# Order of work in two stages and added bursts of matmuls in an eight-stage transformer kernel

## The chip, the cores and the metric

The kernel runs on one core of a Trainium2 chip. The metric is the device time of one execution in microseconds; lower is better. Before the change three runs took 1298.83 to 1298.93 us, with a median of 1298.92.

## The reference

The kernel computes four transformer layers on `x` (8 batches of 100 tokens, 256 features, float32). Each layer is a cross-attention and a feed-forward part, each behind a layer norm and added to `x`. The context has 8 x 361 rows of 256 features.

```python
x = x + sim_xattn(_layernorm(x), ctx)            # L0: similarity attention
x = x + gated_experts(_layernorm(x))             # L0: 8 experts, weights from distances
x = x + xattn64(_layernorm(x), ctx)              # L1: 16 heads of 64, layer norm at its end
x = x + ternary_ffn(_layernorm(x))               # L1: ternary weights, conv of 3 taps, silu
x = x + xattn16(ctx, ctx, _layernorm(x), mask)   # L2: 16 heads of 16, masked softmax
x = x + moe(_layernorm(x), top=2)                # L2: 9 experts of 704, two per token
x = x + xattn16_sigmoid(_layernorm(x), ctx)      # L3: 16 heads of 16, sigmoid
x = x + moe(_layernorm(x), top=1)                # L3: 8 experts of 704, one per token
```

The expert weights of the first feed-forward part come from distances; the roots of these are what the change divides up:

```python
residuals = norm(x[:, None, :] - proj)           # (tokens, 8): one root for each token and expert
rw = softmax(-residuals)
fw = rw * (top-2 mask & (rw > 1/8));  w = fw / fw.sum()
out = x @ Wp.T + bp + sum_e w[e] * (x @ We[e].T + be[e])
```

The 64-wide attention, which is the longest stage, is the plain one:

```python
scores = einsum('bqhd,bkhd->bhqk', q, k) / 8     # 100 x 361 for each batch and head
out = softmax(scores) @ v;  out @ Wo + bo + residual, then a layer norm
```

## The kernel before, in words

The program has eight stages, one function each, in the order of the reference. A stage is one block with a program for each engine, written out by hand: TensorE (`pe`) has the matmuls and the transposes, VectorE (`dve`) and ScalarE (`act`) the rest, GpSimd (`pool`) powers and smaller work, SyncE (`sp`) starts the transfers. The engines meet in semaphores that count, and at a barrier at the end of each block. PSUM has eight banks of 128 x 512 float32 (`ps[0]` to `ps[7]`). The class `Norm` does a layer norm in pieces for each batch: statistics on VectorE, `power` on GpSimd (L199), `finish` (L205) on the engine that it is given, `turn` (L211, two transposes on TensorE) and `columns` (the copy out, L217).

`gated_experts` (L688): batch after batch TensorE projects the tokens, and `lengths(b)` sums the squared projections to squared distances, for four batches (GB) in one bank. For each group of four, `squared` (VectorE) makes distances, GpSimd takes the roots with one power over 100 x 32 (L729), `nearest` subtracts from the nearest, ScalarE makes exponentials and `shares` makes weights. Behind the last batch TensorE runs the expert matmuls of batch 0 (L780), and then a matmul for the flag of the reference's `any`. The stage ends with the norm of the next one, whose `finish` ran on GpSimd.

`head64_attention` (L943): a batch has 8 pairs of heads (PB), the stage has 64 pairs (PAIRS). In iteration p TensorE issues `scores(p + 1)` (L1092), the first half of the transposes of pair p - 1 (`turn`, L1100), a key projection of the next batch, the other half, a value projection of the next batch, `attend(p - 2)` (L1117), and, once for each batch, `project` (L1127). Scores have four banks of their own. Everything else takes turns in the four others, in the order of a list of names that the function writes ahead (`names`, `order`); `free_at` holds for each name which count of which semaphore frees its bank. Scores of pair p wait until the exponentials of pair p - 2 are done. VectorE reduces each pair's scores to a negative maximum (L1179), copies values, and normalises the exponentials (L1188); ScalarE makes the exponentials (L1302) and copies the transposes out (L1309). The last batch has no next batch, so TensorE has no projections of keys and values among its pairs there.

`ternary_ffn` (L1354) starts with transposes of the norm and projections with ternary weights (L1427 adds the bias as a bf16 matmul of 512 columns, L1431 multiplies) and ends with the norm of the next stage. `head16_softmax` (L1590) and `head16_sigmoid` (L1937) start with a query projection and scores; the first takes four heads at a time, the second does values on GpSimd. `routed_ffn` (L2142) is called twice, with two experts for each token and with one: router logits (L2309), ranks on VectorE, counts by matmuls, gathering of rows by DMA, and then tiles of 128 rows of one expert, with 44 matmuls for the gate and up part (L2357) and 12 for the down part (L2394). With two experts FRONT is 5, and TensorE also does projections of the next stage's context in between; with one FRONT is 0.

The program before has no matmul whose result is not read.

Of the kernel before, what the change touches and what calls it, by code (L numbers as in the profile page):

```python
# [144 lines left out]
def batches(body):  # L145

    for b in range(NB):
        body(b, b % 2, b // 2, b + 1 < NB)

# [538 lines left out]
def gated_experts(core, io):  # L688
# [7 lines left out]
    with Stage(core) as st:  # L696
# [16 lines left out]
        with st.block() as block:  # L713
# [8 lines left out]
            @block.gpsimd  # L722
            def _(pool):
                pool.memset(V2[:, :, :], 0.0).then_inc(v2_zeroed.sem, 1)
                st.clear(pool)
                for g in range(2):
                    group = slice(g * GB, (g + 1) * GB)
                    pool.wait_ge(d2_ready.sem, g + 1)
                    pool.tensor_tensor(R[:, group, :], R[:, group, :],  # L729
                                       core.half[:, 0:GB * E].rearrange("s (b e) -> s b e", e=E),  # L730
                                       ALU.pow).then_inc(root_ready.sem, 1)
                for b in range(NB):
                    norm.power(pool, b)
                    norm.finish(pool, b)

            @block.tensor
            def _(pe):
# [28 lines left out]
                def lengths(b):  # L766
                    pe.wait_ge(yv_ready.sem, b + 1)
                    for q in range(4):
                        at = (b % GB) * E + 2 * q
                        ins = pe.matmul(ps[4 + b // GB][0:S, at:at + 2], YV[b % 2][:, q, :], core.halves[:, :], start=True,  # L770
# [55 lines left out]
            def _(dve):  # L826
# [19 lines left out]
                def squared(g):  # L846
                    r = R[:, g * GB:(g + 1) * GB, :]
                    dve.wait_ge(r_psum.sem, GB * (g + 1))
                    dve.wait_ge(xx_ready.sem, GB * (g + 1))
                    chain.step(dve.tensor_tensor(r, ps[4 + g][0:S, 0:GB * E].rearrange("s (b e) -> s b e", e=E),  # L850
                                                 wide(xx[:, g * GB:(g + 1) * GB], E), ALU.add))
                    dve.tensor_scalar(r, r, 0.0, None, ALU.max).then_inc(d2_ready.sem, 1)

                def nearest(g):
                    group = slice(g * GB, (g + 1) * GB)
                    dve.wait_ge(root_ready.sem, g + 1)
# [37 lines left out]
                for b in range(NB):  # L894
                    product(b)
                    if b == GB + 1:
                        squared(0)
                    if b == GB + 2:
                        nearest(0)
                shares(0)  # L900
                squared(1)
# [9 lines left out]
                for b in range(NB):  # L911
                    add(b)

            @block.scalar
            def _(act):
# [8 lines left out]

                for b in range(NB):
# [4 lines left out]
                for g in range(2):  # L930
                    group = slice(g * GB, (g + 1) * GB)
                    act.wait_ge(e_in.sem, g + 1)
                    act.activation(RW[:, group, :], R[:, group, :], ACT.Exp).then_inc(e_ready.sem, 1)
# [9 lines left out]
def head64_attention(core, io):  # L943
# [8 lines left out]
    with Stage(core) as st:  # L952
# [25 lines left out]
        for p in range(PAIRS + 4):  # L978
# [8 lines left out]
            names += [("o", b - 1)] if p >= PB and m == 3 else []  # L987
        order, free_at, act_n, dve_n = {}, [], 0, 0
        for name in names:
            order[name] = len(free_at)  # L990
            if name[0] in "qkt":
# [35 lines left out]
        with st.block() as block:  # L1027
# [26 lines left out]
            def _(pe):  # L1054
# [84 lines left out]
                for p in range(PAIRS + 4):  # L1139
# [214 lines left out]
def ternary_ffn(core, io):  # L1354
# [8 lines left out]
    with Stage(core) as st:  # L1363
# [18 lines left out]
        with st.block() as block:  # L1382
# [17 lines left out]
            def _(pe):  # L1400
# [50 lines left out]

                turn(0)
# [7 lines left out]
                for i in range(NB + 3):  # L1460
# [129 lines left out]
def head16_softmax(core, io):  # L1590
# [7 lines left out]
    with Stage(core) as st:  # L1598
# [66 lines left out]
        with st.block() as block:  # L1665
# [39 lines left out]
            def _(pe):  # L1705
# [1058 lines left out]
```

## Time and profile before

| | |
|---|---|
| runs | 1298.83 to 1298.93 us, median 1298.92 us |
| profiled execution, its own time | 1306.33 us |
| span of its profile | 1304.3 us |
| mean granted TensorE clock | 0.916 of full |
| TensorE (PE) busy | 1184.2 us, 91% |
| its weight loads (PEld) | 871.6 us, 67% |
| VectorE (DVE) | 592.0 us, 45% |
| ScalarE (ACT) | 460.5 us, 35% |
| GpSimd (POOL) | 220.0 us, 17% |

The times of the profile are of one execution, from the start of its span. "Busy" counts instructions that work, not waits; busy PE is not PE at its peak. The granted clock is what the chip allows TensorE, as a share of 2.4 GHz: 1.00 is 2.4 GHz and 0.50 is 1.2 GHz. In stretches a number in between is a mean over time at the one and time at the other.

### The profile page before, as it was taken

The numbers are of one execution on the slowest core, as the hardware profiler recorded it, in microseconds if no ns is written. First come the engines' busy times: TensorE is split into PE (matmuls) and PEld (weight loads), VectorE is DVE, ScalarE is ACT, GpSimd is POOL, SyncE is SP. The second block draws the span as 40 slices with busy tenths as digits, with TensorE's granted clock in tenths as the row PEclk, the third lists the DMA queues.
The fourth block names the chain that finished last, engine by engine and source line by source line (L and its number), as shares of the span: only waits on it lengthen the run. The fifth ranks groups of instructions, "written<-read, shape, count | busy, mean of one in ns | idle before, by whom it ended". The sixth has DMA issues, their size and how long they took to land. (4 is left out here: it accounts for less than half of the span.)

```text
span 1304.3 us, 23389 instructions
## 1 busy us (share of the span) xinstructions
PE 1184.2 (91%) x8739; PEld 871.6 (67%) x8739; DVE 592.0 (45%) x1776; ACT 460.5 (35%) x1314; POOL 220.0 (17%) x296
## 2 busy tenths in 40 slices
PE   5989898999999999986998999799999979976998
PEld 3878344455555555555985777568999956656997
DVE  3543651455655665553664688542222252342222
ACT  1211002353344346431224689622222235621221
POOL 2132224000000000000121122102222225311221
PEclk8988899999999999965995699989999987977999
DMA  8414000000000000000003133058989510038991
GB/s 235 138 73 162 1 1 23 12 13 12 2 12 12 1 13 2 1 1 17 1 1 94 40 80 87 22 215 348 334 313 322 183 59 2 2 116 352 318 333 61
DMA packets 30912, 130.84 MB, mean 100 GB/s; under 512 B 5457, under 2 KB 10713, under 8 KB 25233
## 3 DMA queue, kind: packets, MB, share of 16 engines
q1 hardware_dynamic: 26994, 118.34, 25.9%
q0 software_dynamic: 3808, 11.01, 3.0%
q8 instruction: 71, 1.16, 0.4%
q14 instruction: 39, 0.32, 0.1%
HBM read 122.30 MB, written 7.05 MB: 99 GB/s over the span
## 5 line engine op out<-in xcount | busy, mean ns | idle before, releaser
L2357 PEld LDWEIGHTS psum<-XT,gu 128*128 128x128 f32 x1540 | 180.0, 195 | 3.4 <-issue 1.8
L2357 PE MATMUL psum<-XT,gu 128*128 128x128 f32 x1540 | 180.5, 278 | 1.2 <-ACT XT L2562 1.2
L1302 ACT ACTIVATE A<-psum,neg_max 100x361 f32<-100x361 f32 x128 | 72.0, 563 | 192.7 <-DVE neg_max L1179 192.7
L2516 DVE TENSOR_TENSOR H<-G,psum 128x256 f32<-128x256 f32 x70 | 29.5, 421 | 183.5 <-ACT G L2574 183.5
L2394 PE MATMUL psum<-wd,H 128*128 128x256 f32 x420 | 96.5, 380 | 0.0
L1100 PEld LDWEIGHTS psum<-ident,A 100*121 100x121 f32 x384 | 57.5, 197 | 49.9 <-DVE A L1188 28.5
L1079 PE MATMUL psum<-Wv,ctT 128*121 128x512 f32 x192 | 90.3, 597 | 0.0
L2574 ACT ACTIVATE G<-psum 128x256 f32<-128x256 f32 x70 | 26.8, 383 | 175.9 <-PE psum L2357 175.9
L1071 PE MATMUL psum<-ctT,Wk 128*128 128x361 f32 x256 | 88.6, 473 | 0.0
L1172 DVE COPY V<-psum 121x512 f32<-121x512 f32 x48 | 33.2, 692 | 112.4 <-PE psum L1079 112.3
L199 POOL TENSOR_TENSOR norm_rstd<-norm_mv,minus_half 100x1 f32<-100x1 f32 x56 | 32.1, 572 | 308.1 <-DVE norm_mv L192 305.3
L2394 PEld LDWEIGHTS psum<-wd,H 128*128 128x128 f32 x420 | 77.2, 191 | 8.9
L1737 PEld LDWEIGHTS psum<-ident,A 100*121 100x121 f32 x384 | 57.3, 212 | 29.1 <-ACT A L1902 19.7
L1737 PE MATMUL psum<-ident,A 100*121 100x100 f32 x384 | 72.2, 316 | 4.3 <-ACT A L1902 4.3
L1902 ACT ACTIVATE A<-A,neg_top 100x361 f32<-100x361 f32 x128 | 74.8, 588 | 0.0
L1827 DVE CUSTOM_DVE_ANT_0 A<-psum,mask 100x361 f32<-100x361 f32 x128 | 62.9, 530 | 16.9 <-PE psum L1729 15.3
L1100 PE MATMUL psum<-ident,A 100*121 100x100 f32 x384 | 68.1, 293 | 1.4 <-DVE A L1188 1.4
L1092 PE MATMUL psum<-Kt,Q 64*100 64x361 f32 x256 | 57.0, 523 | 11.0 <-ACT A L1302 10.7
L1117 PEld LDWEIGHTS psum<-AT,V 121*64 121x64 f32 x768 | 38.1, 147 | 38.0 <-ACT AT L1309 26.4
L217 ACT ACTIVATE NT<-psum 128x200 f32<-128x200 f32 x56 | 18.5, 337 | 122.7 <-PE psum L211 122.6
L1050 POOL TENSOR_TENSOR rstd<-mv,minus_half 100x1 f32<-100x1 f32 x8 | 4.4, 550 | 333.3 <-DVE mv L174 333.3
L780 PE MATMUL psum<-We,NT 128*100 128x512 f32 x128 | 60.1, 625 | 0.0
(345 smaller groups left out, 2110.9 us busy)
## 6 DMA issues: line engine op xcount, KB each, us to landing
gu<-in_gu SPq DMA_DIRECT2D x35, 1408.0 KB, 8.7
wd<-in_down SPq DMA_DIRECT2D x35, 768.0 KB, 7.6
ctT<-in_ctT SPq DMA_DIRECT2D x24, 363.0 KB, 3.6
V<-in_ctv SPq DMA_DIRECT2D x8, 726.0 KB
ctk<-in_ctk SPq DMA_DIRECT2D x8, 363.0 KB
gu<-in_ctT SPq DMA_DIRECT2D x8, 363.0 KB, 6.2
We<-in_We SPq DMA_DIRECT2D x1, 2048.0 KB
w<-in_w SPq DMA_DIRECT2D x2, 1024.0 KB, 13.7
```

Source lines behind the costliest of these rows:

```text
L780: ins = pe.matmul(ps[2 + q][0:S, :], NT[:, k, token(b)], w["We"][:, k, q * 512:(q + 1) * 512], start=k == 0, stop=k == KD - 1)
L1071: ins = pe.matmul(unit(name)[:, 0:KV], w["Wk"][:, k, m * P:(m + 1) * P], ctT[b % 2][:, k, 0:KV], start=k == 0, stop=k == KD - 1)
L1079: ins = pe.matmul(unit(name)[0:KT, :], ctT[b % 2][:, k, t * KT:(t + 1) * KT], w["Wv"][:, k, 512 * c:512 * (c + 1)], start=k == 0, stop=k = ...
L1092: pe.matmul(ps[2 * (p % 2) + c][0:S, 0:KV], Q[b // HB][half, m, tokens], Kt[b % 2][half, m, :], start=True, stop=True).then_inc(s_psum.sem, 1)
L1100: ins = pe.transpose(unit(name)[0:KT, t * S:(t + 1) * S], A[n % 4][:, t * KT:(t + 1) * KT], core.ident[0:S, 0:S])
L1117: ins = pe.matmul(unit(name)[64 * c:64 * c + 64, 0:S], V[b % 2][:, t, at:at + 64], AT[(2 * p + c) % 4][:, t, :], start=t == 0, stop=t == N ...
L1302: act.activation(A[n % 4][:, 0:KV], ps[n % 4][0:S, 0:KV], ACT.Exp, bias=neg_max[:, n % 4:n % 4 + 1], accum_out=total[:, n % 4:n % 4 + 1]). ...
L1737: ins = pe.transpose(unit(name)[0:KT, t * S:(t + 1) * S], A[n % 16][:, t * KT:(t + 1) * KT], core.ident[0:S, 0:S])
L1827: dve.tensor_tensor_reduce(A[n % 16][:, 0:KV], ps[g][0:S, 0:KV], mask[b % 2][:, :], 1.0, LOWEST, ALU.mult, ALU.max, top[:, n % 16:n % 16 + ...
L1902: act.activation(A[n % 16][:, 0:KV], A[n % 16][:, 0:KV], ACT.Exp, bias=neg_top[:, n % 16:n % 16 + 1], accum_out=total[b % 2][:, m, c, g:g ...
L2357: ins = pe.matmul(out, weights[:, k, :], XT[t % 2][:, k, :], start=k == 0, stop=k == KD - 1)
L2394: ins = pe.matmul(ps[4 + t % 2][:, 0:D], H[t % 2][:, c, :], wd[t % NW][:, c, :], start=c == 0, stop=c == NC - 1)
```

## The change

The change adds a function `spin`, which issues n matmuls of the 128 x 128 bf16 identity with itself, repeated to 512 columns, into a PSUM bank; nothing reads the result. It is called in six stages (179 matmuls in all): behind each of the pairs 57 to 63 of the 64-wide attention (three each) and at that stage's end (20); at the start (8) and end (17) of the ternary stage; at the start of the softmax stage (4 and 8); at the start (3) and end (10) of the sigmoid stage; in the top-2 stage (8 behind the logits, 24 at the end); and in the top-1 stage (16 behind the logits, 18 behind the counts, 22 ahead of the first tile). In the 64-wide attention a burst has a name in the list (`("x", p)`), so it takes its turn among the four banks, and its bank is free when the burst itself is done.

In `gated_experts` the distances and roots are taken batch by batch (100 x 8) rather than in two groups of four. `lengths` changes between two banks and waits until the one that it uses has been read. The choice among the first group (`nearest(0)`, `shares(0)` and the exponential between them) moves into the loop over batches, and the last `finish` moves from GpSimd to VectorE. In the 64-wide attention VectorE's `maximum` runs one pair ahead.

```diff
+def spin(core, pe, bank, n):
+    for _ in range(n):
+        ins = pe.matmul(bank.rearrange("p (a c) -> p a c", a=4), core.identb[:, :], pair(core.identb[:, :], 4), start=True, stop=True)
+    return ins
...  gated_experts, pool
-                for g in range(2):
-                    group = slice(g * GB, (g + 1) * GB)
-                    pool.wait_ge(d2_ready.sem, g + 1)
-                    pool.tensor_tensor(R[:, group, :], R[:, group, :], ..., ALU.pow).then_inc(root_ready.sem, 1)
+                for b in range(NB):
+                    pool.wait_ge(d2_ready.sem, b + 1)
+                    pool.tensor_tensor(R[:, b, :], R[:, b, :], core.half[:, 0:E], ALU.pow).then_inc(root_ready.sem, 1)
                 for b in range(NB):
                     norm.power(pool, b)
-                    norm.finish(pool, b)
+                    if b < NB - 1:
+                        norm.finish(pool, b)
...  pe
                 def lengths(b):
                     pe.wait_ge(yv_ready.sem, b + 1)
+                    if b >= 2:
+                        pe.wait_ge(d2_ready.sem, b - 1)
...  experts
-                        pe.wait_ge(d2_ready.sem, q - 1)
+                        pe.wait_ge(d2_ready.sem, NB + q - 3)
...  dve
+                def squared(b):
+                    dve.wait_ge(r_psum.sem, b + 1)
+                    dve.wait_ge(xx_ready.sem, b + 1)
+                    dve.tensor_scalar(R[:, b, :], ps[4 + b % 2][0:S, 0:E], xx[:, b:b + 1], 0.0, ALU.add, ALU.max).then_inc(d2_ready.sem, 1)
                 for b in range(NB):
                     product(b)
+                    if b > 0:
+                        squared(b - 1)
                     if b == GB + 1:
-                        squared(0)
-                    if b == GB + 2:
                         nearest(0)
-                shares(0)
-                squared(1)
+                    if b == GB + 2:
+                        shares(0)
+                squared(NB - 1)
                 nearest(1)
                 shares(1)
...
+                norm.finish(dve, NB - 1)
...  act, in the loop over batches
+                    if b == GB + 2:
+                        exponential(0)
...  head64_attention, names
+            names += [("x", p)] if PAIRS - PB < p < PAIRS else []
+        names += [("x",)]
...  free_at
+            if name[0] == "x":
+                free_at.append((unit_psum, len(free_at) + 1))
...  pe
                     if p >= PB and m == 3:
                         project(b - 1)
+                    if PAIRS - PB < p < PAIRS:
+                        unit_free(pe, ("x", p))
+                        spin(core, pe, unit(("x", p)), 3).then_inc(unit_psum.sem, 1)
+                unit_free(pe, ("x",))
+                spin(core, pe, unit(("x",)), 20).then_inc(unit_psum.sem, 1)
...  dve
+                maximum(0)
                 for p in range(PAIRS + 4):
                     b, m = p // PB, p % PB
-                    if p < PAIRS:
-                        maximum(p)
+                    if p + 1 < PAIRS:
+                        maximum(p + 1)
...  ternary_ffn, pe
+                spin(core, pe, ps[7], 8)
                 turn(0)
...
+                    if i == NB:
+                        pe.wait_ge(hp_ready.sem, 2 * NB)
+                    if i >= NB:
+                        spin(core, pe, ps[0], 3)
                 for b in range(NB - 2, NB):
+                    spin(core, pe, ps[0], 4)
                     pe.wait_ge(norm.nt_ready.sem, b)
...  head16_softmax, pe
                 query(0)
+                spin(core, pe, ps[6], 4)
...
                         scores(Q)
+                    if Q == 0:
+                        spin(core, pe, ps[6], 8)
...  head16_sigmoid, pe
                 query(0)
+                spin(core, pe, ps[6], 3)
...
                 project(NB - 1)
+                spin(core, pe, ps[2], 10)
                 norm.turn(pe, NB - 1, ps[1])
...  routed_ffn, pe: behind the logits, behind the counts, ahead of turn(0), ahead of each norm.turn
+                spin(core, pe, ps[7], 8 if FRONT else 16)
+                if not FRONT:
+                    spin(core, pe, ps[7], 18)
+                if not FRONT:
+                    spin(core, pe, ps[7], 22)
+                        if b >= 2:
+                            spin(core, pe, ps[6], 4)
```

## Rows read from the trace of the kernel before

**Rows 1.** The page's 40 slices: granted clock in tenths, slices of 32.6 us.
```profile
PEclk8988899999999999965995699989999987977999
```
**Rows 2.** Stretches: length, busy PE, PEld, DVE, ACT, POOL, clock, DMA share, GB/s.
```profile
141.50:146.70 5.20, 5.20 (x10) 2.69 (x11) 4.25 (x11) 0.00 (x0) 0.52 (x1) 0.50 0.01 3
236.00:551.00 315.00, 305.59 (x1742) 173.93 (x1742) 179.73 (x457) 142.75 (x438) 6.60 (x12) 1.00 0.03 8
550.90:601.40 50.50, 42.30 (x236) 28.96 (x234) 21.80 (x64) 15.47 (x50) 1.10 (x2) 0.63 0.00 1
608.20:622.80 14.60, 10.96 (x80) 10.41 (x81) 5.33 (x16) 3.39 (x7) 0.23 (x4) 0.56 0.12 38
682.60:692.20 9.60, 5.24 (x32) 3.85 (x32) 5.37 (x16) 2.73 (x7) 2.35 (x3) 0.68 0.01 2
696.20:699.60 3.40, 1.87 (x13) 0.88 (x14) 2.03 (x9) 0.00 (x0) 1.46 (x1) 1.00 0.84 192
699.60:740.60 41.00, 40.06 (x268) 28.22 (x268) 20.51 (x82) 24.54 (x75) 3.22 (x3) 0.50 0.28 74
740.60:837.00 96.40, 93.03 (x1178) 67.71 (x1176) 79.06 (x310) 86.69 (x275) 22.02 (x25) 1.00 0.25 62
1074.60:1096.90 22.30, 18.86 (x193) 12.85 (x193) 2.87 (x9) 9.72 (x21) 12.73 (x17) 0.53 0.01 2
1160.90:1196.00 35.10, 18.43 (x119) 17.51 (x120) 11.79 (x43) 3.36 (x7) 3.27 (x5) 0.57 0.83 310
```
**Rows 3.** Waits of PE, 236 to 551: us in all, times, longest.
```profile
PE psum L1092 <- ACT A L1302: 4.5, 7, 1.4
PE psum L1117 <- ACT AT L1309: 4.1, 5, 1.1
```
**Rows 4.** Timeline of the last 64-wide batch: start, us, instruction, [wait before it].
```profile
550.87 0.85 PE L1092 MATMUL psum<-Kt,Q 64*100 64x361 f32 x4
551.65 0.88 PE L1100 MATMUL psum<-ident,A 100*121 100x100 f32 x6
551.98 0.90 DVE L1179 TENSOR_REDUCE neg_max<-psum 100x2 f32<-100x722 f32 x1
552.46 0.74 PE L1117 MATMUL psum<-AT,V 121*64 121x100 f32 x12
...
558.11 1.53 PE L1092 MATMUL psum<-Kt,Q 64*100 64x361 f32 x4 [0.76 <-ACT A L1302]
...
594.87 6.52 PE L1127 MATMUL psum<-Wo,OT 128*100 128x256 f32 x16 [0.62 <-DVE OT L1194]
```
**Rows 5.** Timeline of the ternary stage: two pairs at the two clock levels.
```profile
618.82 0.63 PE L1427 MATMUL psum<-bias,ones_b 96*100 96x512 bf16 x1
619.25 3.71 PE L1431 MATMUL psum<-w,HP 128*100 128x128 f32 x24
...
675.82 0.38 PE L1427 MATMUL psum<-bias,ones_b 96*100 96x512 bf16 x1
676.04 2.78 PE L1431 MATMUL psum<-w,HP 128*100 128x128 f32 x24
```
**Rows 6.** Timeline of the gated experts, around the second group's roots.
```profile
124.51 9.62 PE L780 MATMUL psum<-We,NT 128*100 128x512 f32 x16
128.49 5.43 POOL L729 TENSOR_TENSOR R<-R,half 100x32 f32<-100x32 f32 x1 [6.32 <-DVE R L852]
```
**Rows 7.** Groups by line, the norm's finish: busy us, mean ns, idle before.
```profile
L205 POOL TENSOR_SCALAR N<-X,norm_mv,norm_rstd 100x256 f32<-100x256 f32 x23 | 28.2, 1226 | 2.4
L205 DVE TENSOR_SCALAR N<-X,norm_mv,norm_rstd 100x256 f32<-100x256 f32 x33 | 13.5, 410 | 7.7 <-POOL norm_rstd L199 7.6
```
**Rows 8.** Timeline of the routed stages: first two of top 1, last of top 2.
```profile
1160.94 5.47 PE L2309 MATMUL psum<-Wr,NT 128*100 128x8 f32 x32 [0.68 <-PEq L1961]
1185.51 7.84 PE L2357 MATMUL psum<-XT,gu 128*128 128x128 f32 x44 [0.56 <-ACT XT L2562]
...
1041.58 5.08 PE L2357 MATMUL psum<-XT,gu 128*128 128x128 f32 x44
```

More of the change, by code:

```diff
@@ L725, in _ @@
                 st.clear(pool)
-                for g in range(2):
-                    group = slice(g * GB, (g + 1) * GB)
-                    pool.wait_ge(d2_ready.sem, g + 1)
-                    pool.tensor_tensor(R[:, group, :], R[:, group, :],
-                                       core.half[:, 0:GB * E].rearrange("s (b e) -> s b e", e=E),
-                                       ALU.pow).then_inc(root_ready.sem, 1)
+                for b in range(NB):
+                    pool.wait_ge(d2_ready.sem, b + 1)
+                    pool.tensor_tensor(R[:, b, :], R[:, b, :], core.half[:, 0:E], ALU.pow).then_inc(root_ready.sem, 1)
                 for b in range(NB):
                     norm.power(pool, b)
-                    norm.finish(pool, b)
+                    if b < NB - 1:
+                        norm.finish(pool, b)
             @block.tensor
@@ L767, in lengths @@
                     pe.wait_ge(yv_ready.sem, b + 1)
+                    if b >= 2:
+                        pe.wait_ge(d2_ready.sem, b - 1)
                     for q in range(4):
-                        at = (b % GB) * E + 2 * q
-                        ins = pe.matmul(ps[4 + b // GB][0:S, at:at + 2], YV[b % 2][:, q, :], core.halves[:, :], start=True,
+                        ins = pe.matmul(ps[4 + b % 2][0:S, 2 * q:2 * q + 2], YV[b % 2][:, q, :], core.halves[:, :], start=True,
                                         stop=True)
@@ L844, in product @@
                                       ALU.mult).then_inc(yv_ready.sem, 1)
[L846 to L852, printed above, removed]
+                def squared(b):
+                    dve.wait_ge(r_psum.sem, b + 1)
+                    dve.wait_ge(xx_ready.sem, b + 1)
+                    dve.tensor_scalar(R[:, b, :], ps[4 + b % 2][0:S, 0:E], xx[:, b:b + 1], 0.0, ALU.add,
+                                      ALU.max).then_inc(d2_ready.sem, 1)
                 def nearest(g):
                     group = slice(g * GB, (g + 1) * GB)
-                    dve.wait_ge(root_ready.sem, g + 1)
+                    dve.wait_ge(root_ready.sem, GB * (g + 1))
                     chain.step(dve.tensor_reduce(small[:, 0, group], R[:, group, :], AX.X, ALU.min))
@@ L895, in _ @@
                     product(b)
+                    if b > 0:
+                        squared(b - 1)
                     if b == GB + 1:
-                        squared(0)
+                        nearest(0)
                     if b == GB + 2:
-                        nearest(0)
-                shares(0)
-                squared(1)
+                        shares(0)
+                squared(NB - 1)
                 nearest(1)
@@ L923, in projected, with exponential @@
                                    ACT.Copy).then_inc(y_ready.sem, 1)
+                def exponential(g):
+                    group = slice(g * GB, (g + 1) * GB)
+                    act.wait_ge(e_in.sem, g + 1)
+                    act.activation(RW[:, group, :], R[:, group, :], ACT.Exp).then_inc(e_ready.sem, 1)
                 for b in range(NB):
@@ L929, in _ @@
                     act.activation(squares[:, :], N[:, b, :], ACT.Square, accum_out=xx[:, b:b + 1]).then_inc(xx_ready.sem, 1)
[L930 to L933, printed above, removed]
+                    if b == GB + 2:
+                        exponential(0)
+                exponential(1)
                 act.wait_ge(wt_psum.sem, 1)
@@ L990, in head64_attention @@
             order[name] = len(free_at)
-            if name[0] in "qkt":
+            if name[0] == "x":
+                free_at.append((unit_psum, len(free_at) + 1))
+            elif name[0] in "qkt":
                 act_n += 1
```

## The prediction

> **What bounds the kernel now.** I read the profiled execution first by slices: TensorE is busy at nine tenths or more almost everywhere, and its granted clock is full (2.4 GHz) except in slices of 6, 7, 5 and 9 tenths scattered over the program [rows 1]. Matmul time decides, so there are two kinds of loss to look for: PE standing idle, and PE at its lower level (1.2 GHz, 0.50 in the rows). The busy times by stretch, which I read next, put both in places [rows 2]. In the steady part of the 64-wide heads (236 to 551) the clock is 1.00 and PE works 305.59 of 315.00 us; 9.41 us of idling are all that an order can win there. Its two largest waits are scores that wait for an exponential and attends that wait for a copy, both of ScalarE [rows 3]. Behind it, in the last batch of those heads (550.9 to 601.4), there are no key and value projections left to mix in, PE works 42.30 of 50.50 us and the clock averages 0.63. The starts and ends of later stages look the same: thin work, and a clock of 0.53 to 0.68. One stretch speaks another language: 699.6 to 740.6 in the 16-wide softmax has PE busy 40.06 of 41.00 us, and still 0.50; a busy engine at the low level does not come back at once.
>
> What a clock level is worth comes from one pair of rows: the ternary stage's 24 matmuls of 128x128 take 3.71 us low and 2.78 us full, and the bf16 matmul of 512 columns in front of them reaches the next start after 0.43 us low and 0.22 full [rows 5]. The second pair is a whole burst of this change per matmul, since its shape is the same (512 columns, bf16; the rows of the operands differ).
>
> The sum is made against the profiled execution's 1306.33 us (its span is 1304.3); the median of the runs is 1298.92, so 7.41 us come off at the end. Less than 0.2% (2.6 us) is no change that a measurement of this kernel can tell.
>
> **Gated experts.** The second group's root is one GpSimd instruction of 5.43 us over 100x32, between the squared distances and the choice of experts [rows 6]. Behind the change only the last batch's 100x8 stands there. Its bounds are 1.36 us (a quarter) and 5.43; I take 1.6, which is 3.8 less. The weights of the first group (shares(0)) stood on VectorE ahead of the last distances and still do, but now ahead of product(7); this delays lengths(7) and the 16 expert matmuls of 9.62 us behind them, and the matmul that makes the flag is queued behind those. So of 3.8 I keep 3 (2 to 5.4). The stretch that follows is 5.20 us of expert matmuls at 0.50; with a shorter gap in front the clock may not fall: -2 (0 to -2.6). The waits that the eight small roots add on GpSimd hold back only norm work, and that comes later. The last finish goes from POOL, 1.226 us, to DVE, 0.410 [rows 7]: -0.8. Together -5.8.
>
> **Maximum of pair p+1 first.** In iteration p VectorE copied values and normalised pair p after maximum(p); now it reduces the next pair's scores first, so ScalarE has them earlier. At 550.87 scores start and at 551.98 the reduction runs [rows 4]; an exponential no longer sits between a late reduction and the scores two pairs on. Both waits of [rows 3], 4.5 and 4.1 us, can go; the bounds are -4.5 (only the first) and -9 (nearly all idling), and I take -8. Queued behind the new wait on VectorE are value copies and normalise(p); the transposes that read the latter stand one iteration later on PE, which covers it.
>
> **The last 64-wide batch.** At full clock by start-to-start times [rows 4]: scores 550.87 to 551.65, 0.78 a pair; a turn 551.65 to 552.46, 0.81; an attend 0.74. Seven scores, nine turns (six transposes, both heads of a pair) and ten attends remain behind 550.9: 7 x 0.78 + 9 x 0.81 + 10 x 0.74 = 20.2. The two output projections of 16 matmuls of 256 columns are 6.52 us each at the low level; by the 44 matmuls of 128 columns in 5.08 us [rows 8] each is 16 x 2 x 0.115 = 3.7 at full, 7.4 in all. The bursts behind pairs 57 to 63 are 21 x 0.22 = 4.6. That is 32.2, and 1.8 for the last pair's waits, which have no cover: 34 instead of 50.5, -16.4. This needs the clock to stay up. In the row at 558.11 scores wait 0.76 for an exponential at the low clock; by the new order that wait goes too, and with the bursts PE has no gap left. If the clock falls all the same, the bursts come on top: 21 x 0.43 = +9.0. I take -16.4; the ends are -16.4 and +9. The 20 bursts at the end, 4.4 us, stand while VectorE and ScalarE finish the last rows before the barrier (601.4 to 608.2), so they cost nothing; at the low level they would be 8.6 and show 1.8.
>
> **Ternary stage.** Start (608.2 to 622.8): 14.60 us at 0.56, PE busy 10.96 [rows 2]. Eight bursts stand ahead of the first transposes, 1.8 us full or 3.4 low. At full clock the 10.96 would be about 6.1, so up to 4.8 could be won; the bursts take some of it back: -3 (+2 to -4). End (682.6 to 692.2): PE busy 5.24 of 9.60 at 0.68; 17 bursts of 0.22 fill 3.7 of 4.4 idle, and 5.24 could shrink to 3.6: -0.7 (+1.9 to -0.9).
>
> **Softmax stage.** The bursts stand where PE was at full clock with 1.87 of 3.40 busy and then fell [rows 2]. Twelve are 2.6 us full, 5.2 low, with 1.5 idle to hide them. There ScalarE has no instruction and the DMA share is 0.84: the start waits for data and not for PE, so I expect another thin stretch behind them and the same fall: 0 (+2.5 to -12). The -12: the 41 us at 0.50 carry 268 transposes, scores and attends, the following 96.40 carry 1178 at 1.00; at that rate 268 would come in 21.9 us instead of 41, 19 less, of which I put two thirds in reach since the first of them start thinner.
>
> **Routed stage, top 2.** Eight bursts behind the logits, and four ahead of six norm transposes. The logits' pair of levels bounds the start (below): I take -0.5 (+1 to -1.6). At the end 24 x 0.22 = 5.3 us lie in waits for the norm: +0.2 (0 to +1.4).
>
> **Sigmoid stage.** 22.30 us at 0.53, PE busy 18.86, but POOL busy 12.73 with the values, which attends wait for [rows 2]. At full clock throughout PE's 18.86 would be 10.0; if the first three bursts bring the rise forward by half of that, POOL's values are last: -2.5 (+0.5 to -4.6). The ten ahead of the last norm transposes, 2.2 us, stand in its wait.
>
> **Routed stage, top 1.** 35.10 us at 0.57, PE busy only 18.43, beside a DMA of 0.83 share [rows 2]. The 32 logit matmuls take 5.47 us, against 2.9 by the level (-2.6); the first tile's 44 take 7.84 against 5.08 in the top-2 stage (-2.8) [rows 8]. The bursts (16, 18, 22: 12.3 us at full) lie in 16.7 us of idling, while VectorE ranks and rows are gathered; I let 0.9 show. -4.5 (-7, to +7.4 with all of them low: 24.1 us).
>
> **Sum.** -5.8 - 8 - 16.4 - 3 - 0.7 + 0 - 0.5 + 0.2 - 2.5 - 4.5 = -41.2: 1265.1 profiled, 1257.7 by the median.
>
> **The rivals.** (1) *The bursts at starts and ends give nothing*: the clock falls in the gaps between stages all the same (for: 0.50 through 41 us of a busy PE; against: PE idles in exactly the gaps that the bursts fill). Then the terms of the five later stages turn from their -11.0 to some +3.5 of exposed bursts; the gated experts, the order and the last batch stay: -26.7, 1272.2.
> (2) *The clock stays up through the softmax stage's start*: the twelve bursts close the gap there. For: it was at 1.00 right before. Against: the exponential's start leaves PE thin behind them. -12 more: 1245.7.
> (3) *The bursts do not lift the clock, and run low* in front of real work. Then the last batch is +9, and the places where bursts stand ahead of waiting work pay their upper bounds, 2 + 1.9 + 2.5 + 1 + 1.4 + 0.5 + 7.4 = +16.7; of the order's gains 11.8 stay (5.8 less the 2 of clock, and 8). +13.9: 1312.8, slower. It decides once under half of the bursts' stretches reach 1.00. Against it: a bf16 matmul of 512 columns stands in the full-clock row at 675.82 just as in the low one [rows 5].
> (4) *The last batch does not hold the clock, although PE is full.* Six transposes of each pair are a third of its work there; if they do not count, the batch pays +9 instead of -16.4: 1283.1. For: the softmax's low stretch is full of transposes [rows 2]. Against: the steady stretches, with the same transposes, have 1.00.
> The Trainium skill, "TensorE: Matmul & The Clock Gate", Part 4 (PE-mode transpose), says that the full clock does not engage for transposes, since they don't count as PE-busy in the same way. By that rule rival 4 is the outcome, 1283.1; the trace agrees in the softmax's low stretch and not in the steady one, whose transposes stand among projections.
>
> **How the numbers follow.** Forecast 0.53, rival 1 0.22, rival 2 0.13, rival 3 0.05, rival 4 0.07. The range reaches down to rival 2 (1243) and up to rival 4 (1283): outside are rival 3, half of rival 4 and some of the tails, together under 0.2. All but rival 3 are faster by more than 0.2%; a mixture of 1 and 3 could end within it: faster 0.93, same 0.02, slower 0.05.
>
> **What would show it.** The clock of the last batch near 1.00 and its length near 34 us; no waits of scores for exponentials at [rows 3]; roots of 100x8 near 1.6 us; stage starts with 0.7 or more, where 0.53 to 0.57 stand; logits near 2.9 us and the first tile of the top-1 stage near 5.1 [rows 8]; the softmax's 41 us still low. I am wrong in the mechanism if bursts stand at 0.43 us each, and wrong in the sum if the last batch is over 45 us.

## The result, and the profile after

The change runs in 1268.3 us (median of four, 1264.14 to 1270.91), against 1298.88 before: a ratio of 0.9762, with a 95% interval of 0.9734 to 0.9790. The forecast was 1257.7, in a range of 1243 to 1283. Of the 41.2 us that were forecast 30.6 came by the medians; by the two profiled executions, which is what the sum was made of, it is 1306.33 to 1270.91, 35.4 us. Executions of one kernel spread here: two more sets of the change gave 1263.98 (ratio 0.9722, 0.9689 to 0.9755) and 1259.2 (0.9652, 0.9598 to 0.9706) as medians, with single ones from 1252 to 1271. Two of the six executions of the last set, 1275.34 and 1278.98, are over 1.5% above its fastest, count as slow and are left out here and below. The profiled execution of before was one of the longer ones (single ones went from 1294.6 to 1309.8), that of after is 2.6 over its median; so 4.8 of the 10.6 us that are missing (7.4 - 2.6) lie in which executions were profiled.

I followed the same landmarks through both timelines (start of an instruction, or end where the table says so). The lead at one less the lead at the one above is what a stage gained.

| landmark | before | after | lead | gained in the part before it | forecast |
|---|---|---|---|---|---|
| first matmul, gated experts | 90.77 | 93.58 | -2.8 | -2.8 | 0 |
| first matmul, 64-wide heads | 208.32 | 206.32 | 2.0 | 4.8 | 5.8 |
| end of the last value projection | 550.27 | 538.02 | 12.25 | 10.25 | 8 |
| end of the last output projection | 601.39 | 571.69 | 29.7 | 17.45 | 16.4 |
| first matmul, softmax stage | 692.45 | 659.37 | 33.1 | 3.4 | 3.7 |
| logits, top 2 | 846.37 | 814.69 | 31.7 | -1.4 | 0 |
| first query projection, sigmoid stage | 1077.17 | 1045.94 | 31.2 | -0.45 | 0.3 |
| logits, top 1 | 1160.94 | 1127.52 | 33.4 | 2.2 | 2.5 |
| end of the last result | 1299.11 | 1264.00 | 35.1 | 1.7 | 4.5 |

The slices of the granted clock, beside [rows 1]:

```profile
PEclk9999899999999999999995899799999998998999
```

Most dips are shallower; the deepest that stays (5 tenths, and 8 behind it) is the softmax stage's start. The stretches that answer to [rows 2], in the same columns: the steady part and the last batch of the 64-wide heads, start and end of the ternary stage, start and rest of the softmax stage, start of the sigmoid stage and of the top-1 stage (the routed one with one expert for each token):

```profile
234.10:538.70 304.60, 304.20 (x1742) 173.30 (x1741) 181.05 (x458) 150.06 (x440) 6.62 (x12) 1.00 0.03 8
538.00:571.70 33.70, 32.74 (x269) 21.07 (x269) 21.55 (x63) 14.86 (x48) 1.10 (x2) 1.00 0.01 1
578.50:590.80 12.30, 10.14 (x88) 7.65 (x89) 5.24 (x16) 3.40 (x7) 0.23 (x4) 0.86 0.15 45
650.60:659.10 8.50, 6.76 (x48) 4.05 (x46) 5.37 (x16) 2.73 (x7) 2.35 (x3) 1.00 0.00 0
665.30:707.00 41.70, 39.89 (x272) 27.71 (x272) 21.61 (x88) 24.56 (x75) 3.22 (x3) 0.57 0.28 76
707.00:803.90 96.90, 93.58 (x1178) 67.93 (x1177) 79.11 (x310) 86.79 (x275) 22.07 (x25) 0.99 0.25 62
1043.00:1063.00 20.00, 17.13 (x196) 11.22 (x195) 2.56 (x9) 9.26 (x20) 12.23 (x16) 0.74 0.01 2
1127.50:1162.00 34.50, 28.76 (x187) 20.70 (x188) 11.79 (x43) 3.37 (x7) 3.28 (x5) 0.90 0.84 315
```

In the first line PE idles 0.40 us where it idled 9.41; the work is the same 1742 matmuls. In the second the clock is 1.00 where it was 0.63, and the last batch lasts 33.7 us. The only wait that the profile lists for PE in the steady stretch, beside [rows 3], is this one (us, times, longest):

```profile
PE psum L1107 <- ACT A L1323: 0.4, 1, 0.4
```

### The profile page after: what moved, and what is told of

Read it like the earlier page. It is cut to its first block and busy times, and to the rows that moved or that the text cites. A ratio compares the mean times of both kernels' runs of the same rounds, so it can differ in the third digit from the quotient of the medians.

```text
span 1269.2 us, 23769 instructions
## 1 busy us (share of the span) xinstructions
PE 1197.2 (94%) x8918; PEld 866.7 (68%) x8918; DVE 594.2 (47%) x1781; ACT 467.4 (37%) x1314; POOL 221.4 (17%) x301
## 5 line engine op out<-in xcount | busy, mean ns | idle before, releaser
L1330 ACT ACTIVATE AT<-psum 121x300 f32<-121x300 f32 x128 | 53.4, 418 | 124.7 <-PE psum L1115 124.7
L1115 PEld LDWEIGHTS psum<-ident,A 100*121 100x121 f32 x384 | 54.0, 184 | 47.0 <-DVE A L1208 21.9
L1764 PEld LDWEIGHTS psum<-ident,A 100*121 100x121 f32 x384 | 56.9, 210 | 30.3 <-ACT A L1932 21.5
L1764 PE MATMUL psum<-ident,A 100*121 100x100 f32 x384 | 72.2, 314 | 5.1 <-ACT A L1932 5.1
L1115 PE MATMUL psum<-ident,A 100*121 100x100 f32 x384 | 64.0, 279 | 0.2 <-DVE A L1208 0.2
L1199 DVE TENSOR_REDUCE neg_max<-psum 100x2 f32<-100x722 f32 x64 | 57.8, 905 | 5.6 <-PE psum L1107 4.8
```

Of the source, the lines that this page charges most:

```text
L1115: ins = pe.transpose(unit(name)[0:KT, t * S:(t + 1) * S], A[n % 4][:, t * KT:(t + 1) * KT], core.ident[0:S, 0:S])
L1199: dve.tensor_reduce(neg_max[:, part], banks[:, :, 0:KV], AX.X, ALU.max, negate=True).then_inc(max_ready.sem, 1)
L1330: act.activation(AT[n % 4][:, :, :], unit(("t", n))[0:KT, 0:NKT * S].rearrange("p (t s) -> p t s", t=NKT), ACT.Copy).then_inc(act_done.sem, 1)
L1764: ins = pe.transpose(unit(name)[0:KT, t * S:(t + 1) * S], A[n % 16][:, t * KT:(t + 1) * KT], core.ident[0:S, 0:S])
```

## The experiments

**What is order, and what is bursts, in the last batch.** Three runs take bursts out or leave the order out, and one changes the kind of burst. Two more, further down, separate the order of the maximum from everything else.

The change without any burst:

```diff
-            names += [("x", p)] if PAIRS - PB < p < PAIRS else []
-        names += [("x",)]
...
-                        spin(core, pe, unit(("x", p)), 3).then_inc(unit_psum.sem, 1)
-                spin(core, pe, unit(("x",)), 20).then_inc(unit_psum.sem, 1)
...
-                spin(core, pe, ps[7], 8)     # and all others
```

> Roots by batch and the maximum ahead stay; all 179 bursts are gone. Theory (the bursts hold the clock in the last 64-wide batch, the order only takes idle time): the gain of the steady 64-wide stretch stays (10 us) and that of the gated experts (about 5), the last batch falls to the low clock again: 1284 us, and its stretch of about 50 us at a clock of 0.6 to 0.7. Rival (the new order alone closes PE's gaps there, the bursts only cost their 0.22 us each): the last batch stays at 1.00 and is shorter by the 21 bursts, 28 to 29 us: about 1269 with the later stages' bursts gone too.

1271.73 us (1268.71 to 1277.99): close to the rival's number, but not for its reason. The ratio to before is 0.9759 (0.9719 to 0.9799), 32.3 us on that chip; the change's three sets have 0.9762, 0.9722 and 0.9652. So order and roots make the larger part of the gain, and the 179 bursts together the smaller one: 5.7 us beside the run with transposes on the same chip (1266.03, below). The last batch by windows, without bursts, and with the bursts of the 64-wide stage alone (the next run), in the columns of [rows 2]:

```profile
533.20:569.40 36.20, 32.18 (x246) 22.76 (x246) 21.38 (x64) 15.04 (x48) 1.10 (x2) 0.86 0.00 1
```
```profile
538.90:572.60 33.70, 32.73 (x268) 21.03 (x269) 21.54 (x64) 14.85 (x48) 1.10 (x2) 1.00 0.00 1
```

So I was wrong to expect about 50 us there: without a burst the new order makes 51.1 (550.3 to 601.4 before) into 36.2. The timeline of two of its pairs and of the last ones (start, us, instruction, wait before it) shows where the clock fell:

```profile
536.27 0.85 PE L1095 MATMUL psum<-Kt,Q 64*100 64x361 f32 x4 [0.16 <-ACT A L1306]
...
538.75 0.85 PE L1095 MATMUL psum<-Kt,Q 64*100 64x361 f32 x4 [0.16 <-ACT A L1306]
...
552.56 0.85 PE L1095 MATMUL psum<-Kt,Q 64*100 64x361 f32 x4 [0.16 <-ACT A L1306]
554.84 0.88 PE L1103 MATMUL psum<-ident,A 100*121 100x100 f32 x6 [1.43 <-DVE A L1191]
555.65 0.74 PE L1120 MATMUL psum<-AT,V 121*64 121x100 f32 x12
557.10 1.54 PE L1103 MATMUL psum<-ident,A 100*121 100x100 f32 x6 [0.71 <-DVE A L1191]
```

Pairs follow each other in 2.48 us with a wait of 0.16, and the clock stays full; then the last pairs leave PE waiting 1.43 and 0.71 us, and from 557 on the six transposes take 1.54 instead of 0.88.

The bursts of the 64-wide stage without those of the later stages:

```diff
-                spin(core, pe, ps[7], 8)     # and all others outside head64_attention
```

> As the change, but without the 138 bursts outside the 64-wide heads. Theory: the starts and ends of the later stages gain about 5.4 us by their bursts in the profile, so this is 5.4 slower than the change: 1273.7 us. Rival 1 of the prediction (those bursts give nothing): 1268 or less.

1276.4 us (1271.14 to 1283.76). Beside the run with all bursts on the same chip (1266.03, the transposes below) that is 10.4 us, where 5.4 were expected. But it is also 4.7 above the run without any burst, although its last batch is 2.5 shorter; by the landmarks that difference lies in the first stage, the gated experts and the top-1 stage, whose programs are the same in these two runs. So medians of a few runs don't price terms of this size, and lengths of stages by the landmarks, over all 13 profiles, are the better witness. The ternary stage takes 91.1 to 91.7 us in the four profiles without its bursts and 86.0 to 88.7 in the nine with them, the top-1 stage 137.1 to 140.3 against 133.7 to 137.0; in the sigmoid stage the two overlap (81.3 to 86.3, 79.5 to 83.0). Rival 1 of the prediction, that bursts at starts and ends give nothing, falls.

The kernel before with these bursts, and no new order:

```diff
+                    if PAIRS - PB < p < PAIRS:
+                        unit_free(pe, ("x", p))
+                        spin(core, pe, unit(("x", p)), 3).then_inc(unit_psum.sem, 1)
...  and the 20 at the stage's end, with their names and free_at
```

> The kernel before with the 41 bursts of the last 64-wide batch alone: the old order of maxima and the old roots. Theory (three bursts for each pair fill the gaps by themselves): the last batch holds 1.00 and saves 13 to 17 us: 1282 to 1286. Rival (bursts and order need each other: scores that wait for an exponential leave a gap with bursts too, and the clock falls): the bursts come on top at 0.43 us each, +5 to +9: 1304 to 1308.

1300.77 us (1297.36 to 1307.34), a ratio of 0.9988 (0.9959 to 1.0017): no change that can be told, and neither expectation holds by the times. In the profile the last batch does shrink, to 42.7 us at a clock of 0.92, and the 8 us do not show against the spread. Its pairs at full clock:

```profile
554.84 0.85 PE L1104 MATMUL psum<-Kt,Q 64*100 64x361 f32 x4 [1.36 <-ACT A L1319]
555.63 0.88 PE L1112 MATMUL psum<-ident,A 100*121 100x100 f32 x6
556.43 0.73 PE L1129 MATMUL psum<-AT,V 121*64 121x100 f32 x12
557.10 0.82 PE L155 MATMUL psum<-identb 128*128 128x512 bf16 x3
558.39 0.85 PE L1104 MATMUL psum<-Kt,Q 64*100 64x361 f32 x4 [0.46 <-ACT A L1319]
```

From scores to scores it takes 3.55 us, with a wait for the exponential in spite of the burst. The same four rows of the change:

```profile
544.12 0.85 PE L1107 MATMUL psum<-Kt,Q 64*100 64x361 f32 x4
544.90 0.88 PE L1115 MATMUL psum<-ident,A 100*121 100x100 f32 x6
545.71 0.74 PE L1132 MATMUL psum<-AT,V 121*64 121x100 f32 x12
546.37 0.82 PE L155 MATMUL psum<-identb 128*128 128x512 bf16 x3
547.12 0.85 PE L1107 MATMUL psum<-Kt,Q 64*100 64x361 f32 x4
```

3.00 us, without a wait; without bursts it was 2.48. Three bursts cost 0.5 us a pair as long as the clock holds anyway.

The change with six transposes for each burst of three:

```diff
-                        spin(core, pe, unit(("x", p)), 3).then_inc(unit_psum.sem, 1)
+                        flip(core, pe, unit(("x", p)), 6).then_inc(unit_psum.sem, 1)   # 6 x pe.transpose(bank, ident, ident)
```

> As the change, but each burst of three bf16 matmuls behind pairs 57 to 63 is replaced by six float32 transposes of 100x100, about the same time on PE (0.81 us by the turns' rows); the 20 at the end stay. Theory (what counts is that PE has no gap): the same time as the change, 1268 us, last batch at 1.00. Rival 4 of the prediction (transposes do not hold the clock): the last batch falls to the low level and pays some 20 us: about 1288.

1266.03 us (1263.89 to 1267.98), as the change, and its last batch:

```profile
538.30:571.80 33.50, 32.08 (x290) 23.22 (x290) 21.54 (x63) 14.96 (x48) 1.10 (x2) 1.00 0.00 1
```

Rival 4 falls: filling the gap with transposes holds the clock as well.

**The same 2 x 2 from the other side.** The change again, and beside it the change with the maximum at its old place:

> The change itself, once more, on the chip of the three runs beside it, since its executions spread over 7 us: 1264 to 1271 us, median 1268.

1263.98 us (1259.86 to 1266.59).

```diff
-                maximum(0)
-                    if p + 1 < PAIRS:
-                        maximum(p + 1)
+                    if p < PAIRS:
+                        maximum(p)
```

> The change with all its bursts and roots, but the maximum of pair p at the top of iteration p as before. Theory formed after the first four runs (the order makes most of the gain, since at the same clock a pair of the last batch takes 3.55 us in the old order and 3.01 in the new): the steady stretch has its 10 us back and the last batch takes about 42.7 us instead of 33.7: 19 us over the change, 1287. Rival (my first reading: the bursts hold the clock, and this is what shortens the last batch): only the steady stretch is lost, 10 us, 1278.

1283.0 us (1277.01 to 1288.43), 19.0 over the change: the theory's 19. The steady part and the last batch of it:

```profile
229.80:542.20 312.40, 302.97 (x1726) 172.23 (x1726) 178.17 (x454) 142.73 (x438) 6.59 (x12) 1.00 0.03 8
542.20:584.70 42.50, 35.56 (x269) 22.98 (x269) 22.39 (x64) 15.28 (x51) 1.10 (x2) 0.92 0.00 1
```

The first has its 9.4 us of idling back; the second is close to the 42.7 of the old order with bursts above. And the change without the 41 bursts of this stage, those of later stages kept, with the change beside it once more:

> The change once more, beside the two runs that follow: 1264 to 1268 us.

1259.2 us (1252.38 to 1267.27).

> The change without its 41 bursts in the 64-wide stage; those of the later stages stay. Theory (the order makes the gain of the last batch, and the bursts only keep the clock for its tail): as in the run without any burst the clock falls in the last pairs, the batch takes 36 us instead of 33.7 and the ternary stage starts at the low clock: 3 to 5 us more than the change beside it. First reading (the bursts are worth most of the 17 us): 12 or more. If the bursts' own 0.5 us a pair outweigh the clock: no slower.

1268.56 us (1263.69 to 1270.27): 9.4 over the change by the medians, between the 3 to 5 and the 12, and the two ranges overlap, so the times don't decide. The traces do: the last batch takes 36.1 us for the 33.7 of the change beside it and the ternary stage 88.0 for 87.5, together 2.9, near the theory's 3; the rest of the difference lies in stages whose programs are the same in both. Its last batch:

```profile
533.50:569.60 36.10, 32.14 (x246) 22.73 (x246) 21.35 (x63) 15.04 (x48) 1.10 (x2) 0.86 0.00 1
```

Length of the last batch in us, two profiles of each but the first:

| | no bursts | three behind each pair |
|---|---|---|
| old order | 51.1 | 42.7, 42.5 |
| new order | 36.2, 36.1 | 33.7, 33.7 |

**Bursts only where the clock fell.**

```diff
-            names += [("x", p)] if PAIRS - PB < p < PAIRS else []
+            names += [("x", p)] if PAIRS - 4 < p < PAIRS else []     # and the same in pe
```

> The change with bursts only behind pairs 61 to 63 (9 instead of 21) and at the stage's end. Without any burst a pair took 2.49 us from scores to scores, with three of them 3.01, and the clock fell only when the last pairs left PE waiting for normalised rows. Theory: four pairs by 0.52 us, 2.1 us less than the change, clock still 1.00: last batch 31.6 us, 1266 by the median. Rival: the gaps of 0.16 us at each pair let the clock fall: the last batch 36 us or more.

Between the two: the last batch lasted 32.7 us (537.11 to 569.83 by the same landmarks) with its clock full, 1.0 less and not 2.1, since the pairs that lost their bursts now waited at 554.79 and 558.77 for normalised rows (0.39 and 0.90). The median, 1269.6 (1258.16 to 1274.58), lies 5.6 over the change; the spread is 16 us, so whether the 1.0 us is worth anything stays open.

**Three edits in three stages.**

```diff
                         query(b + 1)                      # softmax stage
+                    if Q in (1, 2):
+                        spin(core, pe, ps[6], 5)
...
-                    spin(core, pe, ps[7], 22)             # top 1
+                    spin(core, pe, ps[7], 34)
...
-                    if b == GB + 2:                       # gated experts, dve
-                        shares(0)
                 squared(NB - 1)
+                shares(0)
```

> The change with three edits in three stages, to be read apart in the trace. (1) Softmax stage: five bursts more at quads 1 and 2 each. Theory: PE stays at or comes back to full clock within the first quads, and of the 37.6 us at the low clock some 30 go: -12 us (rival 2 of the prediction). Rival: the clock falls all the same, +2 to +4 us. (2) Top-1 stage: 34 bursts instead of 22 ahead of the first tile, up to the landing of the rows. Theory: the tile's 44 matmuls take 5.1 us instead of 7.6: -2.5. Rival: the bursts end too late, 0 to +1. (3) Gated experts: shares(0) behind squared(7), beside the last root, instead of ahead of product(7). Theory: lengths(7) and the expert matmuls start 4.7 us earlier and the flag 3 us earlier: -3. Rival: the second group's shares come later by what the first take beyond the root, 5.0 less 3.3: +1.7. In all -17: 1251 us; by the rivals 1274.

1246.97 us (1244.92 to 1254.56), against 1263.98 for the change beside it: 17.0, the number expected; ratio to before 0.9598 (0.9561 to 0.9634). The three parts don't add up to it as expected, though. By the landmarks, against the profile of the change beside it, the softmax stage is 13.2 us shorter (12 were expected), the gated experts 1.5 (3), and the top-1 stage 0.3 longer (2.5 shorter). What follows shows each at its place, beside the first profile of the change. (1) From the first masked maximum to the last attend the softmax stage of the change takes 142.40 us at a mean clock of 0.86, and this one 127.20 at 1.00:

```profile
664.80:807.20 142.40, 137.27 (x1502) 98.04 (x1500) 101.87 (x401) 111.68 (x351) 25.70 (x29) 0.86 0.25 65
```
```profile
660.00:787.20 127.20, 122.33 (x1512) 87.22 (x1510) 101.70 (x401) 111.56 (x351) 25.69 (x29) 1.00 0.29 72
```

The low stretch is gone with ten matmuls more. Their place in the timeline, first in the change, then in this run:

```profile
667.55 0.69 PE L1743 MATMUL psum<-NT,twice 128*128 128x100 f32 x4
669.03 1.14 PE L1764 MATMUL psum<-ident,A 100*121 100x100 f32 x6 [0.80 <-ACT A L1932]
670.68 0.84 PE L1764 MATMUL psum<-ident,A 100*121 100x100 f32 x3 [0.50 <-ACT A L1932]
671.45 1.54 PE L1756 MATMUL psum<-ctT,Qm 32*100 32x361 f32 x8
```
```profile
662.68 0.69 PE L1742 MATMUL psum<-NT,twice 128*128 128x100 f32 x4
663.21 1.24 PE L155 MATMUL psum<-identb 128*128 128x512 bf16 x5
664.29 1.02 PE L1763 MATMUL psum<-ident,A 100*121 100x100 f32 x6
665.83 0.56 PE L1763 MATMUL psum<-ident,A 100*121 100x100 f32 x3 [0.53 <-ACT A L1933]
666.32 0.87 PE L1755 MATMUL psum<-ctT,Qm 32*100 32x361 f32 x8
```

In the change PE waits for the first exponentials, the clock falls at 670.8 and the next scores take 1.54 us; with a burst in that wait they take 0.87. (2) Top 1, the bursts, the rows' transposes and the first tile, in the change and then in this run:

```profile
1127.52 2.96 PE L2341 MATMUL psum<-Wr,NT 128*100 128x8 f32 x32 [0.68 <-PEq L1991]
...
1141.23 4.91 PE L155 MATMUL psum<-identb 128*128 128x512 bf16 x22
1149.05 0.69 PE L2385 MATMUL psum<-ident,rows_in 128*128 128x128 f32 x2 [2.91 <-DMA rows_in<-rows_dram,source]
1150.30 7.62 PE L2392 MATMUL psum<-XT,gu 128*128 128x128 f32 x44 [0.56 <-ACT XT L2601]
```
```profile
1119.99 7.50 PE L155 MATMUL psum<-identb 128*128 128x512 bf16 x34
1127.60 0.44 PE L2386 MATMUL psum<-ident,rows_in 128*128 128x128 f32 x2
1128.60 5.15 PE L2393 MATMUL psum<-XT,gu 128*128 128x128 f32 x44 [0.56 <-ACT XT L2602]
```

22 bursts left 2.91 us in front of the rows' landing and the first tile ran low; 34 reach it, and the tile takes 5.15. That the bursts must reach the landing does not follow: in three other profiles 22 sufficed too (5.15 behind waits of 2.56, 2.58 and 2.70), in three they half did (6.78 behind 2.66, 2.67 and 2.69). Nor is the stage shorter: from its first logits to the end of the last result it takes 136.48 us in the change and 136.47 in this run, since the rows' transposes start 23.41 us behind the first logits here and 21.53 there, so the tile ends only 0.8 sooner. In the change beside it, with 22 bursts, the tile took 5.15 as well and the stage 136.20. Where both came, transposes by 21.8 and a tile of 5.15, the stage took 134.8 (third set of the change) and 133.7 (the last run below). (3) Gated experts, the change and then this run:

```profile
127.88 1.49 PE L777 MATMUL psum<-halves,YV 128*100 128x2 f32 x8 [4.19 <-DVE YV L849]
129.23 9.91 PE L787 MATMUL psum<-We,NT 128*100 128x512 f32 x16
138.97 0.43 PE L817 MATMUL psum<-any_over,ones 100*100 100x1 f32 x4
139.51 0.16 DVE L911 TENSOR_SCALAR flag<-psum 100x1 f32<-100x1 f32 x1 [2.47 <-PE psum L817]
```
```profile
123.21 8.79 PE L787 MATMUL psum<-We,NT 128*100 128x512 f32 x16
131.83 0.43 PE L817 MATMUL psum<-any_over,ones 100*100 100x1 f32 x4
134.22 0.16 DVE L910 TENSOR_SCALAR flag<-psum 100x1 f32<-100x1 f32 x1
```

From the stage's first matmul (93.58 and 92.45) the flag is read 45.9 us later in the change and 41.8 here, and it no longer waits for PE. That is 4.2 us, where 3 were expected. Much of it is the clock, though: in the change beside it the same program reads the flag 45.0 us behind the first matmul, and its whole stage lasts 110.1 us against 112.7 in the change's first profile and 108.6 here. So moving shares(0) is worth 3.2 at the flag and 1.5 at the end of the stage.

**Bursts ahead of three barriers**, on top of the last run:

```diff
+                pe.wait_ge(exp_ready.sem, NB)             # end of the first stage
+                pe.wait_ge(m_ready.sem, NB)
                 for b in range(4, NB):
+                    spin(core, pe, ps[0], (0, 0, 9, 6)[b - 4])
                     out_turned(b)
+                spin(core, pe, ps[0], 3)
...
-                spin(core, pe, unit(("x",)), 20).then_inc(unit_psum.sem, 1)
+                spin(core, pe, unit(("x",)), 29).then_inc(unit_psum.sem, 1)
...
+                        if Q > QUADS + 4:                 # softmax stage, ahead of the last norm.turn
+                            spin(core, pe, ps[0], 14)
```

> The run with more bursts in the softmax stage, 34 ahead of the first tile and shares(0) behind squared(7), and besides bursts in three gaps ahead of a stage's barrier: 9, 6 and 3 around the last turns of the first stage, 29 instead of 20 at the end of the 64-wide heads, and 14 ahead of the last norm turn of the softmax stage. Theory: the gated experts' first 16 matmuls take 2.0 us instead of 3.7 and the rest of their start follows (-2.5), the ternary start loses its low clock (-1.5), the logits of the top-2 stage take 3.0 instead of 5.5 and their projections follow (-3.5): 7 less than 1247, 1240 us. Rival: the gap of the barrier alone lets the clock fall, as the prediction's rival 1 has it: 1247.

1245.7 us (1243.16 to 1248.49), ratio to before 0.9556 (0.9523 to 0.9589) on another chip: not told apart from 1246.97. The low clock at the gated experts' start did go (the 16 matmuls there took 2.02 us), but it came at 134.8 to 141.6 instead; the gated experts' last addition ended 105.1 us behind their first matmul, in the run before it 105.4. Of the two other places, the ternary stage came out no shorter (87.7 us, 87.4 in the run before it), and the logits of the top-2 stage did run at full clock (3.19 us for 5.47), and that stage took 229.2 us for 230.1. What a burst wins at its place need not be there at the end of its stage.

## Why the prediction was right, and where it was not

**The direction and the range** hold, and the largest terms are near: the order in the steady stretch (10.25 for 8: the idling fell by 9.0, and the busy time of the same 1742 matmuls by 1.4, so the 9.41 of idling were not "all that an order can win"), the last batch (17.45 for 16.4), the ternary stage (3.4 for 3.7), the sigmoid stage (2.2 for 2.5), the distances' root (1.64 us a batch for 1.6), the logits of top 1 (2.96 for 2.9).

**The last batch was right in size; its cause was left to the bursts too far.** The prediction says that the 16.4 need the clock to stay up and that "with the bursts PE has no gap left". The 2 x 2 above shows that the order alone gives 15 of the 17.4 us, and the bursts 2.5 on top of it, by keeping the clock through the tail; in the old order they give 8.5. The reason is in the rows at full clock: a pair's chain of scores, maximum, exponential and next scores is 3.55 us long in the old order, PE's own work 2.3. That the clock was low before because PE waited fits this: with the order alone, and no burst, the batch's mean clock goes from 0.63 to 0.86.

**Steps that failed.** By the leads 6.1 of the 41.2 us are missing, and the five later stages, put at -11.0, gained 5.4: the terms for their bursts were twice too large. In the top-1 stage "7.84 against 5.08" for the first tile was counted at -2.8 and did not come in this execution (7.62). More bursts alone would not have brought it: behind 22 the tile took 5.15, 6.78 or 7.62 in different profiles, and of the five profiles with 5.15 (behind 22 bursts or 34) only the two whose rows came about as early as here have a shorter stage (134.8 and 133.7 us; the others 136.2 to 136.8). The term counted a shorter tile as a shorter stage.

The first stage, which the change does not touch, came out 2.8 us longer; no term stood for it. There the twelve matmuls of a batch (L401, after the change L409) take 2.77 us low and 1.50 full; they took 1.50 from 34.38 on before, and 2.77 still at 35.14 and 1.50 from 43.25 on after, so the clock rose later, which the first two slices of the granted clock (8 and 9 before, 9 and 9 after) don't show. Over all profiles the gated experts' first matmul comes between 90.1 and 94.5, so this is not told apart from the spread.

The gated experts fell 1.0 short in this profile: shares(0) ahead of product(7) delays the expert matmuls of [rows 6], which began at 129.23 and not earlier than at 124.51, and the flag behind them waited 2.47 us for PE. How much that costs depends on the clock: of the nine profiles with this order four have the stage at 110.1 to 110.2 us, 7.4 less than before and more than the 5.8 forecast, and five at 112.5 to 113.3. The softmax stage, forecast at 0, lost 1.4: its low stretch was still there, as expected, with 37.5 of 41 us.

**The rivals.** Rival 1 falls with the run that has only the 64-wide bursts (10.4 us slower; the prediction had 11.0 for these stages and 3.5 of cost), and by the lengths of the ternary and the top-1 stage, though the outcome lies half way: 5.4 of the 11.0. Rival 3 falls with the last batch at 1.00 and the gains of the stages behind it. Rival 2 did not happen in the change; ten more bursts made it happen, worth 14.5 us there by the landmarks against the first profile of the change (the lead grows from 5.6 at the stage's start to 20.1 at its end) and 13.2 against the one beside it, for the 12 put down. The last run has the same ten and a stage as short. Rival 4 falls with the transposes. The Trainium skill, "TensorE: Matmul & The Clock Gate", Part 4 (PE-mode transpose), says that transposes don't count as busy for the full clock; here 42 more of them in place of 21 matmuls left the clock at 1.00 for 33.5 us, so in this mix with matmuls the trace does not agree. The profile lists these transposes as MATMUL, and no run shows whether they use the transpose mode of which that part speaks.

**Open:** whether bursts at only the last pairs are better, and how much of a single time comes from where the clock happens to fall; within one set the times of one kernel spread by 0.3 to 16 us, so the 0.2% (2.6 us) that the prediction calls the limit of what can be told was far too fine. How near a single median comes to a forecast is then in part luck, and so it is that the 17.0 of the run with three edits met its 17.

## What to carry to other kernels

Ask first what PE waits for at a low clock: here a reduction done one pair earlier on VectorE took out the wait and gave 15 us in a place where bursts gave 2.5 on top of it (and 8.5 without it). Without any burst the kernel had the larger part of the gain. Bursts can pay where PE must wait for others, as in the softmax stage, but look at the end of the stage for what they are worth: a first tile 2.5 us shorter left the top-1 stage as long as it was, because the rows came later. When work moves ahead of a producer on the same engine (shares(0) ahead of product(7)), look up who waits for the producer.

## What the runs showed that I had not expected

A busy TensorE can stay at the low clock: in the softmax stage 39.89 of 41.70 us busy at 0.57, and it was the same work, at 1.00 throughout, once ten full-size bf16 matmuls stood in its first two gaps. Whether it was the filled gap or the size of these matmuls, no run tells. And the same stage runs in different times because the low stretches fall differently: the three profiles of the change and the one with transposes spent 37.5 us at the low clock at the softmax stage's start, the one with the old maximum 27.3 and the one with late bursts 10.2; the edits of these two are in another stage.
